# Finishing the last image of a convolution-attention kernel: six half tiles on DVE, six stores, TensorE's last terms half by half

## The chip, the cores and the metric

The kernel runs on one core of a Trainium2 chip. The metric is the device time of one execution in microseconds (us); lower is better.

Engines: TensorE (PE) multiplies matrices and sums in PSUM, VectorE (DVE) and ScalarE (ACT) work elementwise from SBUF and PSUM, GpSimd (POOL) elementwise from SBUF, and SyncE (SP) issues most of the DMA transfers.

## The reference

A batch of 32 images, each of 384 channels by 32 x 32 points (1024 points, called tokens), float32. Each image is group-normalised, multiplied by a 384 x 384 matrix, weighed per head by a softmax over the 12 heads, scaled, multiplied by a second 384 x 384 matrix, and added to the input:

```
x_n  = group_norm(x)                                  # 32 groups
w    = qkv_w @ x_n                                    # 12 heads of 32 channels
s    = sum over channels of (w / norm(w))^2           # norm over the tokens
Pi   = softmax over heads of (s * temp)
dots = sum over tokens of Pi / (sum Pi) * w^2
out  = -(w * Pi) / (1 + dots)
y    = x + out_w @ out + out_b
```

## The kernel before

An image lies in SBUF as three tiles (T = 3) of 128 partitions x 1024 points (N), one tile being a third of the channels. `X` holds four images, and the result is added into it in place; then it is stored. A PSUM bank takes 512 float32 (`BANK`), so a tile's sum in `acc` is two halves (HALVES = 2), one bank each.

Both products run in float32r in three terms: each operand is split into a high part and the remainder (UH and UL for the second product's right side, W2H and W2L for its weights), and the terms are high x high (n = 0), high x low weights (n = 1), and low x high weights (n = 2). `term` (L652) issues one such term for one of three k tiles, as one matmul per half.

The images pass through a software pipeline written out by hand: every engine has its own list of steps (`pipeline`, L322) with a loop over four images at a time and the first and last images written out. Each engine takes its instructions strictly in order, and semaphores tie the engines to each other. In the steady state, the second product of image j - 1 runs on TensorE behind the first product of image j.

The last image (31) is treated apart. The matters that the change touches are:

- TensorE, `product_by_k` (L718): for the last image the terms n = 0 and 1 run k by k for all three tiles, then the UL terms (n = 2), for which the last image uses the buffers named XH and XL. Tiles 0 and 1 take their UL terms in pairs of halves, with `m2_done` raised after each tile; tile 2 takes them half by half, with `half_ready` after the first half and `m2_done` after the second.
- DVE, `last_step` (L1065): it makes the low parts (`u_lo`, L1077), adds the tile of image 30 that ACT had copied out of PSUM (`finish_held`, L1050), then adds tile 0 of the last image whole (`finish`, L1090), half 0 of tile 1, and both halves of tile 2 (`finish_half`, L1055). Each addition raises `y_done`.
- ACT and POOL: half 1 of tile 1 is copied out of PSUM with its bias by ACT (L615) and added by POOL (L446), and then stored from ACT's queue (L618).
- SP, `store_part` (L357): it waits for a count of `y_done` and issues one store each: image 30's first two tiles, its held third tile (512 KB), then tile 0 of the last image (512 KB), half 0 of tile 1, and the halves of tile 2 (256 KB each).

Of the kernel before, what the change touches and what calls it, by code (L numbers as in the profile page):

```python
# [39 lines left out]
BANK = 512  # L40
# [43 lines left out]
def conv_attention(nc, x, qkv_w, temp, out_w, out_b, y):  # L84
# [15 lines left out]
    with ExitStack() as ctx:  # L100
# [107 lines left out]
        u_step = sem("u_step")  # L208
        tile_step = sem("tile_step")
        tile_held = sem("tile_held")  # L210
        half_ready = sem("half_ready")
        half_held = sem("half_held")
        half_added = sem("half_added")
        heads_kept = sem("heads_kept")
        heads_widened = sem("heads_widened")
        rows_spread = sem("rows_spread")
# [119 lines left out]
        @block.sync  # L336
        def _(sp):
            def load(j):
                if has(j):
                    if j.follows(2):  # L340
                        sp.wait_ge(x_loaded, j.counts(16, -16))
                    sp.dma_start(X[:, j.slot, :], j.of(x_img)).then_inc(x_loaded, 16)


            for t in range(T):
                sp.dma_start(x_tile(FIRST, t), FIRST.of(x_img)[:, t * N:(t + 1) * N]).then_inc(first_loaded[t], 16)
            sp.dma_start(raw_w1, qkv_w.rearrange("(t p) c -> p t c", t=T)).then_inc(w1_loaded, 16)
            sp.dma_start(raw_w2, out_w.rearrange("(p t) o -> p (t o)", t=T)).then_inc(w2_loaded, 16)
            for j in range(1, SLOTS):
                load(Image(j, j))  # L350

            def store(j):
                if has(j):
                    sp.wait_ge(y_done, j.counts(T, T))
                    sp.dma_start(j.of(y_img), X[:, j.slot, :]).then_inc(y_stored, 16)

            def store_part(j, begin, end, finished):  # L357

                sp.wait_ge(y_done, j.counts(T, finished))
                columns = slice(begin, end)  # L360
                sp.dma_start(j.of(y_img)[:, columns], X[:, j.slot, columns]).then_inc(y_stored, 16)

            def spread_pi(j):

                if has(j):


                    sp.wait_ge(sm_step, j.counts(SM_STEPS, SM_STEPS))
                    tiles = range(1 if by_pe(j) else 0, T)
                    for t in tiles:  # L370
                        rows = pi_dram[t * HPT:(t + 1) * HPT].rearrange("h (b q n) -> q (h b) n", b=BLOCKS, q=QUADS)
                        sp.dma_start(rows, PIT[:, t, :]).then_inc(pi_written[t], 16)
                    for t in tiles:
                        sp.wait_ge(pi_written[t], rows_moved(j, t, 16))
                        heads = pi_dram[t * HPT:(t + 1) * HPT].unsqueeze(0)\
                            .to_broadcast([D, HPT, BLOCKS * QUADS * (QUAD + 1)])
                        sp.dma_start(PIB[:, t].rearrange("p b n -> p (b n)"), heads).then_inc(pi_spread[t], 16)

            def step(i):
                if not i.follows(2):  # L380
                    spread_pi(i)
                    return
                store(i - 2)
                if has(i - 2) and has(i + 2):
                    sp.wait_ge(y_stored, (i - 2).counts(16, 16))
                    load(i + 2)
                spread_pi(i)

            step(FIRST)
            step(FIRST + 1)  # L390
            write_stats(sp, FIRST + BY_MATMUL)
            gather_stats(sp, FIRST + BY_MATMUL)
            pipeline(sp, step, 2, B - 1)
            held = Image(B - 2, B - 2)
            store_part(held, 0, (T - 1) * N, T - 1)
            store_part(held, (T - 1) * N, T * N, T)
            last = Image(B - 1, B - 1)
            store_part(last, 0, N, 1)
            store_part(last, N, N + BANK, 2)
            for h in range(HALVES):  # L400
                store_part(last, (T - 1) * N + h * BANK, (T - 1) * N + (h + 1) * BANK, T + h)
            sp.wait_ge(y_stored, (B - 2 + 2 + T + HALVES) * 16)

        @block.gpsimd
        def _(pool):

            pool.memset(identity[:], 0.0).then_inc(masks_step, 1)
            pool.memset(head_mask[:], 0.0).then_inc(masks_step, 1)
            pool.wait_ge(masks_step, 2)
            pool.affine_select(out=identity[:], in_=identity[:], compare_op=ALU.not_equal, fill=1.0, base=0,  # L410
                               pattern=[[-1, P]], channel_multiplier=1).then_inc(masks_step, 1)
            pool.wait_ge(w2_loaded, 16)
            pool.tensor_copy(mixed_w2.rearrange("p (m d h) -> p m d h", d=D, h=HPT),
                             raw_w2.rearrange("p (m h d) -> p m d h", d=D, h=HPT)).then_inc(w2_mixed, 1)

            def x_lo(j, t):
                if has(j) and j.follows(1):
                    pool.wait_ge(xn_done, j.counts(T, t + 1))
                    pool.wait_ge(xh_done, j.counts(T, t + 1))
                    pool.wait_ge(m1_done, j.counts(T))  # L420
                    pool.tensor_tensor(XL[:, t, :], XN[:, t, :], XH[:, t, :].bitcast(F32),  # L421
                                       ALU.subtract).then_inc(xl_done, 1)

            def step(i):
                for t in range(T):
                    x_lo(i + 1, t)

            pool.wait_ge(xn_done, T)
            pool.wait_ge(xh_done, T)
            pool.wait_ge(xl_done, T - 1)  # L430
            pool.tensor_tensor(XL[:, T - 1, :], XN[:, T - 1, :], XH[:, T - 1, :].bitcast(F32),
                               ALU.subtract).then_inc(xl_done, 1)
            for k in range(T):
                pool.wait_ge(w2_copied, k + 1)
                pool.tensor_tensor(W2L[:, k, :], minus_w2[:, k, :], W2H[:, k, :].bitcast(F32),
                                   ALU.subtract).then_inc(w2_lo, 1)
            step(FIRST)
            pool.wait_ge(tile_step, tile_steps(FIRST, T - 1, TILE_STEPS))
            x_lo(FIRST + 2, 0)
            pool.wait_ge(ul_done[T - 1], 1)  # L440
            x_lo(FIRST + 2, 1)
            x_lo(FIRST + 2, 2)
            pipeline(pool, step, 2, B)
            pool.wait_ge(half_held, 1)
            added = x_tile(Image(B - 1, B - 1), 1)[:, BANK:N]
            pool.tensor_tensor(added, XN[:, 1, 0:BANK], added, ALU.add).then_inc(half_added, 1)  # L446

        @block.scalar
        def _(act):
# [161 lines left out]
            act.activation(XN[:, 0, :], acc[:, T - 1, :], ACT.Identity, bias=bias[:, T - 1:T]).then_inc(tile_held, 1)  # L611
            u_hi(last, 1)
            u_hi(last, 2)
            act.wait_ge(m2_done, last.counts(T, 2))
            act.activation(XN[:, 1, 0:BANK], acc[:, 1, BANK:N], ACT.Identity, bias=bias[:, 1:2]).then_inc(half_held, 1)  # L615
            act.wait_ge(half_added, 1)
            columns = slice(N + BANK, 2 * N)
            act.dma_start(last.of(y_img)[:, columns], X[:, last.slot, columns]).then_inc(y_stored, 16)  # L618

        @block.tensor  # L620
        def _(pe):
# [96 lines left out]
            def product_by_k(j):  # L718

                for k in range(T):  # L720
                    pe.wait_ge(uh_done, j.counts(T, k + 1))
                    for t in range(T):
# [6 lines left out]
                            pe.wait_ge(w_kept, (j + 1).counts(T, t + 1))  # L729
                        for n in (0, 1):  # L730
                            term(acc[:, t, :], t, (W2H, W2L), u_tiles(j), n, k)
                for t in range(T):
                    for k in range(T):
                        if t == 0:
                            pe.wait_ge(ul_done[k], j.counts(1, 1))
                        if not (j.follows(1) and t == T - 1):
                            last = term(acc[:, t, :], t, (W2H, W2L), u_tiles(j), 2, k)
                    if not (j.follows(1) and t == T - 1):
                        last.then_inc(m2_done, 1)
                if j.follows(1):  # L740
                    for h in range(HALVES):
                        for k in range(T):
                            last = term(acc[:, T - 1, :], T - 1, (W2H, W2L), u_tiles(j), 2, k, [h])
                        last.then_inc((half_ready, m2_done)[h], 1)

            def head_sums(i):

# [80 lines left out]
        def _(dve):  # L828
# [226 lines left out]
            def finish_half(j, t, h):  # L1055

                columns = slice(h * BANK, (h + 1) * BANK)
                if (t, h) == (T - 1, 0):
                    dve.wait_ge(half_ready, 1)
                else:  # L1060
                    dve.wait_ge(m2_done, j.counts(T, t + 1))
                dve.scalar_tensor_tensor(x_tile(j, t)[:, columns], acc[:, t, columns], bias[:, t:t + 1],  # L1062
                                         x_tile(j, t)[:, columns], ALU.add, ALU.add).then_inc(y_done, 1)

            def last_step(j):  # L1065
# [3 lines left out]
                for t in range(T):  # L1069
                    u_lo(j, t)  # L1070
                finish_held(j - 1)
                finish(j, 0)
                finish_half(j, 1, 0)
                for h in range(HALVES):
                    finish_half(j, 2, h)

            def u_lo(j, t):  # L1077

# [134 lines left out]
```

## Time and profile before

| | us |
|---|---|
| median of 3 runs | 869.16 (868.57 to 869.3) |
| the profiled execution | 868.29 |
| its span, first to last instruction | 866.4 |
| TensorE busy in it | 851.6 |

The rows further on come from this one profiled execution. Times in them count from the start of the span. A line number such as L656 is that of the kernel before. The span begins and ends inside the execution; 1.9 us of its time lie outside. DVE is busy for 748.3 us, ACT for 529.3 and POOL for 232.3; these are sums over the whole span.

### The profile page before, as it was taken

The numbers are of one execution on the slowest core, as the hardware profiler recorded it, in microseconds if no ns is written. First come the engines' busy times: TensorE is split into PE (matmuls) and PEld (weight loads), VectorE is DVE, ScalarE is ACT, GpSimd is POOL, SyncE is SP. The second block draws the span as 40 slices with busy tenths as digits, with TensorE's granted clock in tenths as the row PEclk, the third lists the DMA queues.
The fourth block names the chain that finished last, engine by engine and source line by source line (L and its number), as shares of the span: only waits on it lengthen the run. The fifth ranks groups of instructions, "written<-read, shape, count | busy, mean of one in ns | idle before, by whom it ended". The sixth has DMA issues, their size and how long they took to land.

```text
span 866.4 us, 14020 instructions
## 1 busy us (share of the span) xinstructions
PE 851.6 (98%) x4302; PEld 678.6 (78%) x4302; DVE 748.3 (86%) x1391; ACT 529.3 (61%) x680; POOL 232.3 (27%) x106
## 2 busy tenths in 40 slices
PE   6999999999999999999999999999999999999997
PEld 5767787777787777787777787777887777887775
DVE  7799889899888889888898898898898888888777
ACT  4667556667555677555676556676555675556642
POOL 2432123331133331133331233321233321233300
PEclk9999999999999999999999999999999999999999
DMA  7324664544664444654535655445655446645225
GB/s 280 140 83 153 225 228 155 209 138 182 225 227 160 184 154 185 226 217 165 177 149 201 228 196 185 159 147 221 227 195 186 146 157 224 227 168 203 84 84 192
DMA packets 45535, 157.98 MB, mean 182 GB/s; under 512 B 20014, under 2 KB 24110, under 8 KB 37550
## 3 DMA queue, kind: packets, MB, share of 16 engines
q1 hardware_dynamic: 37132, 154.65, 48.6%
q10 hardware_dynamic: 8354, 2.85, 1.3%
q14 instruction: 40, 0.33, 0.1%
q8 instruction: 9, 0.15, 0.1%
HBM read 105.01 MB, written 52.47 MB: 182 GB/s over the span
## 4 chain that ended last, share of the span: by engine, by line
PE 95%; DVE 2%; DMA 1%; issue 0%; ACT 0%; ACTq 0%; DVEq 0%
PE acc L656 89%; PE spread_ps L757 5%; DMA bias<-in_L_conv_out_b 1%; DMA PIB<-pi 0%; DVE WS L990 0%; PE acc L639 0%; DVE WV L1047 0%; DMA pi<-PIT 0%; DVE X L1062 0%; DVE W1L L841 0%; DVE stats L867 0%; ACT XH L487 0%; PE spread_ps L633 0%; PE spread_ps L792 0%; ACTq L450 0%
## 5 line engine op out<-in xcount | busy, mean ns | idle before, releaser
L421 POOL TENSOR_TENSOR XL<-XN,XH 128x1024 fp32r<-128x1024 f32 x93 | 222.7, 2411 | 574.2 <-ACT XH L525 548.3
L497 ACT ACTIVATE WS<-acc 128x1024 f32<-128x1024 f32 x96 | 98.3, 1024 | 242.1 <-PE acc L656 193.4
L656 PE MATMUL acc<-XH,W1H 128*128 128x512 f32 x576 | 178.1, 390 | 1.6 <-DVE W1L L841 1.6
L656 PE MATMUL acc<-XH,W1L 128*128 128x512 f32 x576 | 177.5, 389 | 0.0
L656 PE MATMUL acc<-UH,W2H 128*128 128x512 f32 x558 | 172.7, 391 | 0.0
L656 PE MATMUL acc<-UH,W2L 128*128 128x512 f32 x558 | 172.2, 390 | 0.0
L656 PE MATMUL acc<-XL,W1H 128*128 128x512 f32 x576 | 146.3, 390 | 0.0
L656 PE MATMUL acc<-UL,W2H 128*128 128x512 f32 x558 | 145.6, 396 | 0.0
L1095 DVE SCALAR_TENSOR_TENSOR X<-acc,bias,X 128x1024 f32<-128x1024 f32 x93 | 116.3, 1276 | 33.0 <-PE acc L656 32.9
L656 PEld LDWEIGHTS acc<-UL,W2H 128*128 128x128 f32 x558 | 102.2, 188 | 32.7 <-issue 12.4
L656 PEld LDWEIGHTS acc<-XH,W1H 128*128 128x128 f32 x576 | 107.6, 188 | 25.1 <-DVE W1L L841 1.8
L990 DVE CUSTOM_DVE_ANT_0 WS<-PIB,WS 128x1024 f32<-128x1024 f32 x95 | 114.6, 1222 | 13.2 <-DMA PIB<-pi 11.6
L656 PEld LDWEIGHTS acc<-XH,W1L 128*128 128x128 f32 x576 | 108.1, 188 | 22.6
L656 PEld LDWEIGHTS acc<-XL,W1H 128*128 128x128 f32 x576 | 107.9, 188 | 22.3
L656 PEld LDWEIGHTS acc<-UH,W2H 128*128 128x128 f32 x558 | 104.9, 188 | 22.9 <-issue 0.8
L656 PEld LDWEIGHTS acc<-UH,W2L 128*128 128x128 f32 x558 | 104.9, 188 | 22.1
L867 DVE BATCH_NORM_STATS2 stats<-X 128x6 f32<-128x512 f32 x192 | 119.7, 679 | 2.5 <-DMA X<-in_x 2.5
L487 ACT ACTIVATE UH<-WV 128x1024 fp32r<-128x1024 f32 x93 | 95.0, 1055 | 39.9 <-DVE WV L1016 37.3
L515 ACT ACTIVATE XN<-X,norm 128x1024 f32<-128x1024 f32 x93 | 114.7, 1235 | 0.0
L525 ACT ACTIVATE XH<-X,norm 128x1024 fp32r<-128x1024 f32 x93 | 114.4, 1232 | 0.0
L1087 DVE TENSOR_TENSOR UL<-WV,UH 128x1024 fp32r<-128x1024 f32 x93 | 111.5, 1221 | 0.8 <-ACT UH L487 0.3
L1016 DVE SCALAR_TENSOR_TENSOR WV<-WV,dots,PIB 128x1024 f32<-128x1024 f32 x90 | 110.3, 1281 | 1.1
(110 smaller groups left out, 490.4 us busy)
## 6 DMA issues: line engine op xcount, KB each, us to landing
PIB<-pi SPq DMA_DIRECT2D x95, 528.0 KB, 5.2
X<-in_x SPq DMA_DIRECT2D x31, 1536.0 KB, 6.3
out_y<-X SPq DMA_DIRECT2D x30, 1536.0 KB, 6.5
gathered<-stats_rows ACTq DMA_DIRECT2D x28, 72.0 KB, 5.3
pi<-PIT SPq DMA_DIRECT2D x95, 16.5 KB
X<-in_x SPq DMA_DIRECT2D x3, 512.0 KB, 4.7
out_y<-X SPq DMA_DIRECT2D x1, 1024.0 KB, 5.7
out_y<-X SPq DMA_DIRECT2D x2, 512.0 KB, 2.6
```

The source lines that it names most:

```text
L421: pool.tensor_tensor(XL[:, t, :], XN[:, t, :], XH[:, t, :].bitcast(F32), ALU.subtract).then_inc(xl_done, 1)
L487: act.activation(u_tiles(j)[0][:, t, :], w_tile(j, t), ACT.Copy).then_inc(uh_done, 1)
L497: act.activation(square_tile(i, t), acc[:, t, :], ACT.Square, accum_out=sumsq[:, t:t + 1]).then_inc(squared, 1)
L515: act.activation(XN[:, t, :], x_tile(j, t), ACT.Identity, bias=shift_j, scale=rstd_j).then_inc(xn_done, 1)
L525: act.activation(XH[:, t, :], x_tile(j, t), ACT.Identity, bias=shift_j, scale=rstd_j).then_inc(xh_done, 1)
L656: last = pe.matmul(out[:, h * BANK:(h + 1) * BANK], w[:, k, m * P:(m + 1) * P], r[:, k, h * BANK:(h + 1) * BANK], start=(n == 0 and k == 0 ...
L757: last = pe.matmul(scores[q * QUAD:(q + 1) * QUAD, 0:N // QUADS], headsum[:, t, :], block_q, start=(t == 0), stop=(t == T - 1))
L867: last = dve.bn_stats(stats[:, t * HALVES + h, :], x_tile(j, t)[:, h * BANK:(h + 1) * BANK])
L990: dve.tensor_tensor_reduce(in_blocks(square_tile(j, t)), PIB[:, t, :, 0:QUAD], in_blocks(square_tile(j, t)), 1.0, 0.0, ALU.mult, ALU.add, ...
L1016: dve.scalar_tensor_tensor(in_blocks(w_tile(j, t)), in_blocks(w_tile(j, t)), dots[:, 3, t:t + 1], PIB[:, t, :, 0:QUAD], ALU.mult, ALU.mult ...
L1087: dve.tensor_tensor(low[:, t, :], w_tile(j, t), high[:, t, :].bitcast(F32), ALU.subtract).then_inc(ul_done[t], 1)
L1095: dve.scalar_tensor_tensor(x_tile(j, t), acc[:, t, :], bias[:, t:t + 1], x_tile(j, t), ALU.add, ALU.add).then_inc(y_done, 1)
```

## The change

For the last image, TensorE runs all UL terms half by half (three matmuls in a row for each half, for all three tiles) and raises one semaphore, `half_done`, after each. DVE adds all six halves, each on its own count of `half_done`. SP stores them as six stores of 256 KB, each on its own count of `y_done`. The copy on ACT, the addition on POOL and the store from ACT's queue are gone.

```diff
--- before.py
+++ after.py
@@ -208,9 +208,7 @@
         u_step = sem("u_step")
         tile_step = sem("tile_step")
         tile_held = sem("tile_held")
-        half_ready = sem("half_ready")
-        half_held = sem("half_held")
-        half_added = sem("half_added")
+        half_done = sem("half_done")
         heads_kept = sem("heads_kept")
         heads_widened = sem("heads_widened")
         rows_spread = sem("rows_spread")
@@ -395,11 +393,9 @@
             store_part(held, 0, (T - 1) * N, T - 1)
             store_part(held, (T - 1) * N, T * N, T)
             last = Image(B - 1, B - 1)
-            store_part(last, 0, N, 1)
-            store_part(last, N, N + BANK, 2)
-            for h in range(HALVES):
-                store_part(last, (T - 1) * N + h * BANK, (T - 1) * N + (h + 1) * BANK, T + h)
-            sp.wait_ge(y_stored, (B - 2 + 2 + T + HALVES) * 16)
+            for k in range(T * HALVES):
+                store_part(last, k * BANK, (k + 1) * BANK, k + 1)
+            sp.wait_ge(y_stored, (B - 2 + 2 + T * HALVES) * 16)
 
         @block.gpsimd
         def _(pool):
@@ -441,9 +437,6 @@
             x_lo(FIRST + 2, 1)
             x_lo(FIRST + 2, 2)
             pipeline(pool, step, 2, B)
-            pool.wait_ge(half_held, 1)
-            added = x_tile(Image(B - 1, B - 1), 1)[:, BANK:N]
-            pool.tensor_tensor(added, XN[:, 1, 0:BANK], added, ALU.add).then_inc(half_added, 1)
 
         @block.scalar
         def _(act):
@@ -611,11 +604,6 @@
             act.activation(XN[:, 0, :], acc[:, T - 1, :], ACT.Identity, bias=bias[:, T - 1:T]).then_inc(tile_held, 1)
             u_hi(last, 1)
             u_hi(last, 2)
-            act.wait_ge(m2_done, last.counts(T, 2))
-            act.activation(XN[:, 1, 0:BANK], acc[:, 1, BANK:N], ACT.Identity, bias=bias[:, 1:2]).then_inc(half_held, 1)
-            act.wait_ge(half_added, 1)
-            columns = slice(N + BANK, 2 * N)
-            act.dma_start(last.of(y_img)[:, columns], X[:, last.slot, columns]).then_inc(y_stored, 16)
 
         @block.tensor
         def _(pe):
@@ -729,19 +717,21 @@
                             pe.wait_ge(w_kept, (j + 1).counts(T, t + 1))
                         for n in (0, 1):
                             term(acc[:, t, :], t, (W2H, W2L), u_tiles(j), n, k)
-                for t in range(T):
-                    for k in range(T):
-                        if t == 0:
-                            pe.wait_ge(ul_done[k], j.counts(1, 1))
-                        if not (j.follows(1) and t == T - 1):
+                if not j.follows(1):
+                    for t in range(T):
+                        for k in range(T):
+                            if t == 0:
+                                pe.wait_ge(ul_done[k], j.counts(1, 1))
                             last = term(acc[:, t, :], t, (W2H, W2L), u_tiles(j), 2, k)
-                    if not (j.follows(1) and t == T - 1):
                         last.then_inc(m2_done, 1)
                 if j.follows(1):
-                    for h in range(HALVES):
-                        for k in range(T):
-                            last = term(acc[:, T - 1, :], T - 1, (W2H, W2L), u_tiles(j), 2, k, [h])
-                        last.then_inc((half_ready, m2_done)[h], 1)
+                    for t in range(T):
+                        for h in range(HALVES):
+                            for k in range(T):
+                                if t == 0:
+                                    pe.wait_ge(ul_done[k], j.counts(1, 1))
+                                last = term(acc[:, t, :], t, (W2H, W2L), u_tiles(j), 2, k, [h])
+                            last.then_inc(half_done, 1)
 
             def head_sums(i):
 
@@ -1055,10 +1045,7 @@
             def finish_half(j, t, h):
 
                 columns = slice(h * BANK, (h + 1) * BANK)
-                if (t, h) == (T - 1, 0):
-                    dve.wait_ge(half_ready, 1)
-                else:
-                    dve.wait_ge(m2_done, j.counts(T, t + 1))
+                dve.wait_ge(half_done, t * HALVES + h + 1)
                 dve.scalar_tensor_tensor(x_tile(j, t)[:, columns], acc[:, t, columns], bias[:, t:t + 1],
                                          x_tile(j, t)[:, columns], ALU.add, ALU.add).then_inc(y_done, 1)
 
@@ -1069,10 +1056,9 @@
                 for t in range(T):
                     u_lo(j, t)
                 finish_held(j - 1)
-                finish(j, 0)
-                finish_half(j, 1, 0)
-                for h in range(HALVES):
-                    finish_half(j, 2, h)
+                for t in range(T):
+                    for h in range(HALVES):
+                        finish_half(j, t, h)
 
             def u_lo(j, t):
 
```

On TensorE at the end of the program (XL are the low parts, W2H the high weights; `ul_done_0` to `ul_done_2` are raised when DVE has made a low tile), before:

```order
L656 MATMUL acc<-XL,W2H 128x512 [waits ul_done_0]
L656 MATMUL acc<-XL,W2H 128x512
L656 MATMUL acc<-XL,W2H 128x512 [waits ul_done_1]
L656 MATMUL acc<-XL,W2H 128x512
L656 MATMUL acc<-XL,W2H 128x512 [waits ul_done_2]
L656 MATMUL acc<-XL,W2H 128x512 x13
```

and in the changed kernel:

```order
L644 MATMUL acc<-XL,W2H 128x512 [waits ul_done_0]
L644 MATMUL acc<-XL,W2H 128x512 [waits ul_done_1]
L644 MATMUL acc<-XL,W2H 128x512 [waits ul_done_2]
L644 MATMUL acc<-XL,W2H 128x512 [waits ul_done_0]
L644 MATMUL acc<-XL,W2H 128x512 [waits ul_done_1]
L644 MATMUL acc<-XL,W2H 128x512 [waits ul_done_2]
L644 MATMUL acc<-XL,W2H 128x512 x12
```

Both have 18 matmuls. The low tiles are asked for by the first three instead of by the first, third and fifth, and the second half's three waits repeat those of the first.

On DVE, the last instructions of the program before (WV, XH and XL are the last image's weighed product, its high and its low part):

```order
L1047 SCALAR_TENSOR_TENSOR WV<-WV,dots,PIB 128x1024 [waits w_kept,tile_step]
L1087 TENSOR_TENSOR XL<-WV,XH 128x1024 [waits m1_done,tile_step,uh_done] x3
L1053 TENSOR_TENSOR X<-XN,X 128x1024 [waits tile_held]
L1095 SCALAR_TENSOR_TENSOR X<-acc,bias,X 128x1024 [waits m2_done]
L1062 SCALAR_TENSOR_TENSOR X<-acc,bias,X 128x512 [waits m2_done]
L1062 SCALAR_TENSOR_TENSOR X<-acc,bias,X 128x512 [waits half_ready]
L1062 SCALAR_TENSOR_TENSOR X<-acc,bias,X 128x512 [waits m2_done]
```

and in the changed kernel:

```order
L1037 SCALAR_TENSOR_TENSOR WV<-WV,dots,PIB 128x1024 [waits w_kept,tile_step]
L1073 TENSOR_TENSOR XL<-WV,XH 128x1024 [waits m1_done,tile_step,uh_done] x3
L1043 TENSOR_TENSOR X<-XN,X 128x1024 [waits tile_held]
L1049 SCALAR_TENSOR_TENSOR X<-acc,bias,X 128x512 [waits half_done] x6
L100 UNCONDITIONAL_BRANCH
```

The whole tile and three halves have become six halves, each with a wait for the same semaphore.

On SP, the last transfers before (PIB is the last image's softmax spread to all partitions; the rows of `out_y` are the stores of images 30 and 31):

```order
L377 DMA PIB<-pi 128x1x1056 [waits pi_written_2]
L361 DMA out_y<-X 128x2048 [waits y_done]
L361 DMA out_y<-X 128x1024 [waits y_done] x2
L361 DMA out_y<-X 128x512 [waits y_done] x3
L100 UNCONDITIONAL_BRANCH [waits y_stored]
```

and in the changed kernel:

```order
L375 DMA PIB<-pi 128x1x1056 [waits pi_written_2]
L359 DMA out_y<-X 128x2048 [waits y_done]
L359 DMA out_y<-X 128x1024 [waits y_done]
L359 DMA out_y<-X 128x512 [waits y_done] x6
L100 UNCONDITIONAL_BRANCH [waits y_stored]
```

One of the two stores of a whole tile has gone (that of the last image's tile 0), and there are six half stores where there were three, with the fourth on ACT's queue.

## Rows read from the trace of the kernel before

**Rows 1.** The page's first part: busy time, share of span, instructions.

```profile
span 866.4 us, 14020 instructions
PE 851.6 (98%) x4302; PEld 678.6 (78%) x4302; DVE 748.3 (86%) x1391; ACT 529.3 (61%) x680; POOL 232.3 (27%) x106
```

**Rows 2.** Chain of waits from 850: start us, us, what; its last pieces.

```profile
854.90 5.76 PE acc L656 x24
860.67 0.03 issue
860.69 2.11 DVE X L1062 x3
```

**Rows 3.** Timeline: start us, us, engine, line, instruction, count, idle before.

```profile
853.67 3.49 DVE L1087 TENSOR_TENSOR XL<-WV,XH 128x1024 fp32r<-128x1024 f32 x3
...
857.07 1.22 DVE L1053 TENSOR_TENSOR X<-XN,X 128x1024 f32<-128x1024 f32 x1
...
857.77 4.24 PE L656 MATMUL acc<-XL,W2H 128*128 128x512 f32 x18
859.33 1.28 DVE L1095 SCALAR_TENSOR_TENSOR X<-acc,bias,X 128x1024 f32<-128x1024 f32 x1 [1.04 <-PE acc L656]
860.69 0.69 ACT L615 ACTIVATE XN<-acc,bias 128x512 f32<-128x512 f32 x1 [5.84 <-PE acc L656]
860.69 2.11 DVE L1062 SCALAR_TENSOR_TENSOR X<-acc,bias,X 128x512 f32<-128x512 f32 x3
861.46 1.28 POOL L446 TENSOR_TENSOR X<-XN,X 128x512 f32<-128x512 f32 x1 [40.63 <-ACT XN L615]
862.77 0.36 ACTq L618 DMA_DIRECT2D out_y<-X  x1
```

**Rows 4.** Timeline of SP's queue in three short windows: issues of stores.

```profile
858.32 0.34 SPq L361 DMA_DIRECT2D out_y<-X  x1
...
860.64 0.33 SPq L361 DMA_DIRECT2D out_y<-X  x1
...
862.83 0.33 SPq L361 DMA_DIRECT2D out_y<-X  x1
```

**Rows 5.** DMA issues (858.32 or 860.64; 861.47; 862.77; 862.83): KB, us to landing.

```profile
out_y<-X SPq DMA_DIRECT2D x1, 512.0 KB, 2.6
...
out_y<-X SPq DMA_DIRECT2D x1, 256.0 KB, 2.5
...
out_y<-X ACTq DMA_DIRECT2D x1, 256.0 KB, 3.1
...
out_y<-X SPq DMA_DIRECT2D x1, 256.0 KB, 3.2
```

**Rows 6.** Windows: us, busy by engine, granted clock, DMA share, GB/s.

```profile
859.15:860.45 1.30, 1.30 (x7) 1.10 (x6) 1.12 (x1) 0.00 (x0) 0.00 (x0) 1.00 0.99 403
860.70:861.45 0.75, 0.75 (x5) 0.61 (x4) 0.75 (x2) 0.68 (x1) 0.00 (x0) 1.00 0.00 0
861.45:862.75 1.30, 0.56 (x3) 0.14 (x1) 1.30 (x2) 0.00 (x0) 1.28 (x1) 1.00 1.00 403
862.75:863.45 0.70, 0.00 (x0) 0.00 (x0) 0.05 (x1) 0.00 (x0) 0.00 (x0) 1.00 0.99 366
863.45:864.15 0.70, 0.00 (x0) 0.00 (x0) 0.00 (x0) 0.00 (x0) 0.00 (x0) 1.00 1.02 378
864.15:865.60 1.45, 0.00 (x0) 0.00 (x0) 0.00 (x0) 0.00 (x0) 0.00 (x0) 1.00 0.97 365
865.70:866.40 0.70, 0.00 (x0) 0.00 (x0) 0.00 (x0) 0.00 (x0) 0.00 (x0) 1.00 0.00 0
```

**Rows 7.** Single instructions of two lines: ns shortest, median, longest; first, last start.

```profile
L1062 DVE SCALAR_TENSOR_TENSOR X<-acc,bias,X x3: 749/750/750, 860.7 to 862.0; 128x512 f32<-128x512 f32 x3
...
L656 PE MATMUL acc<-XL,W2H x18: 388/389/389, 857.8 to 861.6; 128*128 128x512 f32 x18
```

**Rows 8.** Timeline of SP's queue from 812: three transfers of 128 rows.

```profile
815.08 1.72 SPq L372 DMA_DIRECT2D pi<-PIT  x3
```

## The prediction

> **What bounds the kernel now.** I read the page first: TensorE is busy for 851.6 of 866.4 us [rows 1], so for nearly the whole span only TensorE's work could move the time. The diff touches none of that: the loop and the first images are the same lines. What it touches is the last image's finish, so I went to the chain of waits near its end. There the last piece of TensorE is the 24 matmuls that run to 860.66, and after it come three half-tile additions of DVE, to 862.80 [rows 2]. The chain ends with the last instruction that does work; the 3.6 us from 862.80 to the end of the span stand in no engine row. They are stores.
>
> The timeline of that stretch gives the order of things. DVE adds the held tile of the image before at 857.07, then waits; TensorE starts the last 18 matmuls (the low parts, the diff's "UL") at 857.77 and ends them at 862.01; DVE starts the last image's tile 0, whole, at 859.33; the three halves follow at 860.69, while ACT and then POOL do the fourth half, which ACT stores from 862.77 [rows 3]. SP issues the held tile's store at 858.32, tile 0's at 860.64, and its last half at 862.83 [rows 4].
>
> The windows of the DMA show what this means for the stores. The 16 DMA engines are full from 859.15 to 860.45 (the held tile, 512 KB), idle from 860.70 to 861.45, and then full without a break until 865.60, with nothing after 865.70 [rows 6]. From 861.45 they move the last image's 1,536 KB, at 365 to 403 GB/s. So in the last microseconds the **DMA is the bound**, and it starts late: tile 0's store is issued only when the whole tile is added, 0.75 us of idle DMA after the held tile. After 865.60 there is a fixed remainder: the last landing at 862.83 + 3.2 = 866.03 [rows 4, 5] and the end at 866.4 [rows 1].
>
> **TensorE's order.** The 18 matmuls stay 18, with the same operands; only their order changes, from pairs of halves to three of one half in a row. Each lasts 389 ns [rows 7], and 18 of them take 4.24 us, so one follows another by (4.24 - 0.389)/17 = 0.2265 us [rows 3, 7]. That includes tile 2's halves, which already run three in a row into one bank, so the new order costs nothing: 862.01 stays. Half 1 is complete when its third matmul is: 857.77 + 2 x 0.2265 + 0.389 = 858.61; the others follow 0.68 us apart, and the sixth is at 862.01. The first three matmuls now need all three low tiles within 0.45 us instead of 0.9. DVE made those by 853.67 + 3.49 = 857.16 [rows 3], 0.6 us before TensorE starts, so this wait is covered; were the low tiles late, each microsecond would stand in the end in full.
>
> **DVE's six halves.** Removed: one whole tile (1.28 us) and the handover of a half to ACT (0.69) and POOL (1.28) [rows 3]. Added: three more halves of 0.75 us [rows 7]. DVE ends the held tile at 858.29 and so waits for half 1 at 858.61. After a matmul's end DVE starts some 0.04 us later (859.33 against 857.77 + 5 x 0.2265 + 0.389 = 859.29), so half 1 starts at 858.65. Three halves take 2.11 us although one lasts 0.75, so they follow 0.68 us apart, which is TensorE's own step. The six therefore start 0.68 us apart from 858.65; the sixth starts at 862.05 and ends at 862.80, as now. Were DVE's own step 0.75, it would end at 858.65 + 6 x 0.75 = 863.15, 0.35 us later; the queue below still hides nearly all of that. Behind DVE's new waits nothing else is queued.
>
> **The stores.** Each leaves 0.03 us after its addition (862.80, then 862.83) [rows 3, 4]: 859.43, 860.11, 860.79, 861.47, 862.15, 862.83. The issue holds SP for 0.33 us of each 0.68, so SP keeps up. First data come 0.82 us after the issue: 858.32 to the window that starts at 859.15, 860.64 to 861.45 [rows 4, 6]. So half 1 could start at 860.25, but the held tile occupies the DMA until 860.45. From there the six halves queue up: two halves on SP's queue take 1.40 us (862.75 to 864.15, at 366 and 378 GB/s) [rows 6], so 0.70 each, longer than the 0.68 between issues. The queue never runs dry, and the data end at 860.45 + 6 x 0.70 = **864.65** instead of 865.60: a **gain of 0.95 us**.
>
> The cost of one half on a queue that holds six of them is not in the trace, so I bound it. Dearest: the last two halves, on SP's and ACT's queues at once, take 1.45 us [rows 6], or 0.725 each; then the end is 864.80 and the gain 0.80. Cheapest: at the whole tile's 403 GB/s [rows 6] a half takes 0.65 us and the queue would be through at 864.35; but the sixth half can't end before its own issue allows, 862.83 + 0.82 + 0.70 = 864.35 either, so no gain above 1.25. I take 0.70, as it was measured on the same queue with the same size. All else after the data (landing, end of span) I leave as it is: the last data to the span's end is 0.8 us in both.
>
> In the profiled execution, 868.29 us with a span of 866.4, this makes 867.34. The three runs have their median at 869.16, 0.87 above the profiled one, and I take the gain from that: **868.2 us**. That is 0.11%, and a measurement of this kernel tells about 0.2% (1.74 us) from no change, so it counts as "within 0.2%".
>
> **A rule that speaks against the change.** Three SP stores of the last image follow each other without idle DMA between them [rows 6], and three transfers of 128 rows of another kind are issued by SP within 1.72 us [rows 8], so a store's fixed delay lies beside the data of the one before. The Trainium skill, page "DMA: Bandwidth & Descriptors", section "Rules for kernel authors", asks for at least 1 MiB per DMA for full bandwidth, and its section on the anatomy of one DMA fits 2.0 us plus the bytes at 436 GB/s per DMA (for the path issued by GpSimd). If that were paid in series, six halves would take an estimated 6 x 2.6 = 15.6 us, an end some 9 us later. The windows above don't bear this out for SP's queue.
>
> **Rivals.**
> *The last half's own path decides.* If the queue drains faster than 0.68 us a half, the end is 864.35 and the time 869.16 - 1.25 = 867.9. For: 0.65 at whole tiles' rate. Against: three measured pairs at 0.70 to 0.725.
> *No gain.* The last half leaves SP at 862.83 in both kernels, and its landing took 3.2 us [rows 5]. If those 3.2 us are a property of the last store and not of the queue ahead of it, the end stays: 869.2. Against: a 512 KB store with the DMA free before it lands after 2.6 us, a half after 2.5 [rows 5].
> *Slower: delays in series.* If SP's queue doesn't start a store's preparation before the one ahead is through, each half costs 0.82 + 0.70 = 1.52 us, and six from 859.43 end at 868.55, 2.95 us late: 872.1. It decides from a gap of (865.60 - 864.65)/5 = 0.19 us between stores. For: six stores in a row on this queue are not in the trace, and the present ones had long lain issued when their turn came. Against: rows 6 and 8, as above.
> *The change doesn't do what it says.* The first half would have to wait for more than its three matmuls. The instruction orders leave no such wait, so I give it nothing of its own.
>
> **How the numbers follow.** Forecast (gain 0.8 to 1.0) 0.60; last half's path (867.9) 0.20; no gain (869.2) 0.14; in series (872.1) 0.03; the rest, 0.03, is spread between runs, which lie 0.73 us apart before (868.57 to 869.3). No case reaches a gain of 1.74 us, so faster by over 0.2% is left to spread alone: 0.04. Slower by over 0.2% is the case in series: 0.03. Within 0.2%: 0.93. The range takes in the three likeliest cases, 867.9 to 869.2, and half the spread of the runs below: 867.5 to 869.2.
>
> **What would show it.** In the profile after: six DVE halves from 858.65 (relative to a TensorE start of the low parts at 857.77) 0.68 us apart; TensorE's 18 matmuls still 4.24 us; no idle DMA between the held tile and the first half; data until about 864.65; and some 1.8 us from the last issue at 862.83 to the last data. Wrong if the DMA shows idle windows between halves (the case in series), if data end at 864.35 after such gaps (the path), if the first half starts with tile 0's old time, or if data end earlier and the span doesn't (no gain).

## The result and the profile after

| | before, us | after, us |
|---|---|---|
| median of 22 runs each | 868.56 | 867.5 |
| profiled execution | 868.29 | 867.45 |
| its span | 866.4 | 865.6 |

The ratio is 0.9987, with a 95% interval of 0.9982 to 0.9993: the change makes the kernel faster, by 0.13%. The prediction had 868.2 us, a gain of 0.11%, and put that down as no change.

The timeline of the profile after, from 857 to the last instruction, has the same columns as [rows 3]:

```profile
857.24 1.22 DVE L1043 TENSOR_TENSOR X<-XN,X 128x1024 f32<-128x1024 f32 x1
...
857.92 4.24 PE L644 MATMUL acc<-XL,W2H 128*128 128x512 f32 x18
858.49 4.82 SPq L359 DMA_DIRECT2D out_y<-X  x7
858.80 4.15 DVE L1049 SCALAR_TENSOR_TENSOR X<-acc,bias,X 128x512 f32<-128x512 f32 x6 [0.34 <-PE acc L644]
```

TensorE's 18 matmuls take 4.24 us as in [rows 3]. DVE waits 0.34 us for the first half, starts it 0.88 us after TensorE began the low terms, and ends the sixth at 862.95. From 857.92 that is 5.03, exactly what [rows 3] give for the third half of before (862.80 from 857.77). The gain is not here; counted from the start of these matmuls, both engines end when they ended.

The windows of the profile after (us, busy time by engine, granted clock, DMA share, GB/s) cover the held tile, the last image's six halves in three pairs, and what follows:

```profile
859.30:860.60 1.30, 1.30 (x7) 1.10 (x6) 1.30 (x3) 0.00 (x0) 0.00 (x0) 1.00 1.00 400
860.60:862.00 1.40, 1.40 (x7) 0.94 (x6) 1.40 (x3) 0.00 (x0) 0.00 (x0) 1.00 1.01 379
862.00:863.40 1.40, 0.16 (x1) 0.00 (x0) 0.95 (x2) 0.00 (x0) 0.00 (x0) 1.00 1.01 380
863.40:864.80 1.40, 0.00 (x0) 0.00 (x0) 0.00 (x0) 0.00 (x0) 0.00 (x0) 1.00 0.96 367
864.90:865.60 0.70, 0.00 (x0) 0.00 (x0) 0.00 (x0) 0.00 (x0) 0.00 (x0) 1.00 0.00 0
```

The idle window of [rows 6] (860.70 to 861.45) is gone. The first half's data follow the held tile's at once, each pair of halves takes 1.40 us, and the data end at 864.80, where before they ended at 865.60. The two executions do not start the tail at the same time, so the measure used from here on is the **tail**: from TensorE's start of the low terms (the 18 matmuls on the low parts) to the end of the stores' data. Before it is 865.60 - 857.77 = 7.83 us, after 864.80 - 857.92 = 6.88: 0.95 shorter.

The landing is quicker too. In the DMA issues from 862 to 863.2 of the profile after (KB, us to landing), the last two halves land after 2.3 us, where [rows 5] have 3.1 and 3.2. Less is queued ahead of them: the data end 864.80 - 862.98 = 1.82 us after SP's last issue, where before it was 865.60 - 862.83 = 2.77. The landing and the issue are:

```profile
out_y<-X SPq DMA_DIRECT2D x2, 256.0 KB, 2.3
```

```profile
862.98 0.33 SPq L359 DMA_DIRECT2D out_y<-X  x1
```

### The profile page after: what moved, and what is told of

It is laid out like the page before. It is cut to its first block, busy times and chain, and to the rows that moved or that the text cites. A ratio compares the mean times of both kernels' runs of the same rounds, so it can differ in the third digit from the quotient of the medians.

```text
span 865.6 us, 14021 instructions
## 1 busy us (share of the span) xinstructions
PE 851.8 (98%) x4302; PEld 678.8 (78%) x4302; DVE 748.8 (87%) x1393; ACT 528.9 (61%) x679; POOL 231.2 (27%) x105
## 4 chain that ended last, share of the span: by engine, by line
PE 94%; DVE 3%; DMA 1%; issue 1%; ACT 0%; ACTq 0%; DVEq 0%
PE acc L644 88%; PE spread_ps L747 5%; DVE WS L980 1%; DMA bias<-in_L_conv_out_b 1%; DMA PIB<-pi 0%; DVE X L1049 0%; DVE WV L1037 0%; PE acc L627 0%; DVE UL L1073 0%; DMA pi<-PIT 0%; DVE W1L L831 0%; DVE stats L857 0%; ACT XH L480 0%; ACT UH L480 0%; DVE dots L1032 0%
```

## Experiments

Theory A is that of the prediction: the DMA bounds the tail, and the change starts the last image's data earlier. The tails that it gives were worked out for each kernel ahead of its run. Each measured tail is read from one profile; the two profiles of the changed kernel differ by 0.06 us (6.88 and 6.82).

**TensorE's order of before, the rest changed.** Of the changed kernel, only the last image's low terms and DVE's count differ:

```diff
-for h in range(HALVES):
-    for k in range(T):
-        ... term(acc[:, t, :], t, (W2H, W2L), u_tiles(j), 2, k, [h])
-    last.then_inc(half_done, 1)
+for k in range(T):
+    ... term(acc[:, t, :], t, (W2H, W2L), u_tiles(j), 2, k)
+last.then_inc(half_done, 1)
...
-dve.wait_ge(half_done, t * HALVES + h + 1)
+dve.wait_ge(half_done, t + 1)
```

> TensorE's order of before for the low terms (pairs of halves, one signal per tile), with the six halves on DVE and the six stores of the changed kernel. Measure: from TensorE's start of the low terms to the end of the stores' data; 7.83 us before, 6.88 in the changed kernel. Theory A (the DMA is the bound and starts earlier): the first half is added only 1.56 us after the start, stored at 2.34, data from 3.16, six halves of 0.70 end at 7.36, so half of the gain stays: 0.47 us, ratio to before 0.9995. Theory B (the gain comes from dropping the handover to ACT and POOL and ACT's queue at the end): 6.88 as in the changed kernel, ratio 0.9988.

The timeline and then the windows of this kernel:

```profile
858.24 4.24 PE L644 MATMUL acc<-XL,W2H 128*128 128x512 f32 x18
...
859.80 4.13 DVE L1048 SCALAR_TENSOR_TENSOR X<-acc,bias,X 128x512 f32<-128x512 f32 x6 [1.03 <-PE acc L644]
```

```profile
861.05:861.40 0.35, 0.35 (x3) 0.29 (x2) 0.35 (x2) 0.00 (x0) 0.00 (x0) 1.00 0.00 0
861.40:865.60 4.20, 1.08 (x5) 0.56 (x3) 2.53 (x4) 0.00 (x0) 0.00 (x0) 1.00 1.00 375
865.70:866.40 0.70, 0.00 (x0) 0.00 (x0) 0.00 (x0) 0.00 (x0) 0.00 (x0) 0.61 0.00 0
```

The first half starts 1.56 us after the low terms, the DMA idles again behind the held tile, and six halves take 4.20 us. The tail is 865.60 - 858.24 = 7.36, as theory A has it: in the tails, the order on TensorE carries half of the gain (0.48 us), the six halves with their six stores the other half. ACT and POOL are out of the finish here as well, so dropping the handover does not bring the whole gain (theory B). It need not bring any of it: the first data start 3.16 us after the low terms, where before it was 861.45 - 857.77 = 3.68, and that is more than the 0.47 us by which the tail is shorter. A kernel that keeps the handover and takes the new order was not run. Median 868.08, ratio 0.9995 (0.9986 to 1.0004); by its time alone this kernel can't be told from the one before.

**Whole tiles stored.** Three stores in place of six (SP's last wait, left out here, counts three accordingly):

```diff
-for k in range(T * HALVES):
-    store_part(last, k * BANK, (k + 1) * BANK, k + 1)
+for t in range(T):
+    store_part(last, t * N, (t + 1) * N, (t + 1) * HALVES)
...
```

> The changed kernel with three stores of a whole tile in place of six of a half. Measure as from the start of the low terms to the end of the data (7.83 before, 6.88 changed). Theory A: first store at 2.34, data from 3.16; the last tile is issued at 5.06 and needs 0.82 + 1.30, so the end is 7.18: a gain of 0.65 us, ratio 0.9993. Rival C (each store has a fixed price on the queue, so fewer are better): not above 6.88, ratio 0.9988 or lower.

```profile
857.87 4.24 PE L644 MATMUL acc<-XL,W2H 128*128 128x512 f32 x18
```

```profile
860.72:861.02 0.30, 0.30 (x3) 0.25 (x2) 0.30 (x2) 0.00 (x0) 0.00 (x0) 1.00 0.00 0
861.05:865.10 4.05, 1.06 (x5) 0.56 (x3) 1.85 (x3) 0.00 (x0) 0.00 (x0) 1.00 0.96 386
865.30:866.00 0.70, 0.00 (x0) 0.00 (x0) 0.00 (x0) 0.00 (x0) 0.00 (x0) 1.00 0.00 0
```

Whole tiles move a little faster (4.05 us for the image against 4.20), but start later and leave 0.30 us of the DMA idle. The tail is 7.23, theory A's 7.18 nearly; a price per store that would favour fewer (rival C) is not seen. Median 867.84, ratio 0.9993 (0.9984 to 1.0002).

**Two queues.** Every second half is stored from ACT's queue; SP's loop, left out here, keeps the other three:

```diff
...
+for k in range(1, T * HALVES, 2):
+    act.wait_ge(y_done, last.counts(T, k + 1))
+    columns = slice(k * BANK, (k + 1) * BANK)
+    act.dma_start(last.of(y_img)[:, columns], X[:, last.slot, columns]).then_inc(y_stored, 16)
```

> The changed kernel with the odd halves (second, fourth, sixth) stored from ACT's queue. Measure as from the start of the low terms to the end of the data (7.83 before, 6.88 changed). Theory A: the same 16 DMA engines move the same bytes, 0.70 to 0.725 us a half, so 6.88 to 7.05, ratio 0.9988 to 0.9990. Theory B: the last store is on ACT's queue again, so much of the 0.95 us goes: 7.4 to 7.8, ratio 0.9995 or more.

```profile
857.93 4.24 PE L648 MATMUL acc<-XL,W2H 128*128 128x512 f32 x18
```

```profile
860.60:864.80 4.20, 1.58 (x7) 0.96 (x6) 2.37 (x4) 0.00 (x0) 0.00 (x0) 0.94 1.00 376
```

The tail is 864.80 - 857.93 = 6.87 with one queue or two, and the last half on ACT's queue costs nothing. Median 867.48, ratio 0.9988 (0.9979 to 0.9997).

**The held tile added by POOL, early.** POOL instead of DVE adds the held tile, as soon as ACT has copied it, and its store is issued well before the first half's (SP's part, which waits for `held_added`, is left out here):

```diff
...
+pool.wait_ge(tile_held, 1)
+kept = x_tile(Image(B - 2, B - 2), T - 1)
+pool.tensor_tensor(kept, XN[:, 0, :], kept, ALU.add).then_inc(held_added, 1)
...
-finish_held(j - 1)
```

> The changed kernel with the held tile of the image before added by POOL, which is idle there, as soon as ACT has copied it (about 8 us before DVE adds it now), and stored then. Measure as from the start of the low terms to the end of the data (6.88 changed). Theory A: the held tile's 512 KB no longer stand in the queue ahead of the first half; its data start at 2.48 and six halves end at 6.68, just above the last half's own path (6.58): 0.2 us less than the changed kernel, ratio to before 0.9986 or 0.9985. If the store ahead does not matter: 6.88. A price could come at DVE or TensorE if POOL's addition slows DVE's chain for the second and third tile; then the start of the low terms moves, up to 1 us.

The tail did as theory A says: 868.70 - 861.97 = 6.73 us (6.68 forecast). But the median is 870.72, ratio 1.0021 (1.0012 to 1.003), and the low terms start 3.8 us late, where I had allowed up to 1 us. The timeline shows where (start us, us, engine, line, instruction, idle before):

```profile
849.74 1.28 DVE L1042 SCALAR_TENSOR_TENSOR WV<-WV,dots,PIB 128x1024 f32<-128x1024 f32 x1
...
850.26 3.01 POOL L444 TENSOR_TENSOR X<-XN,X 128x1024 f32<-128x1024 f32 x1 [29.46 <-ACT XN L609]
...
850.94 3.41 DVE L985 CUSTOM_DVE_ANT_0 WS<-PIB,WS 128x1024 f32<-128x1024 f32 x1
...
857.53 0.74 PE L649 MATMUL acc<-XH,W2H 128*128 128x512 f32 x2 [2.35 <-ACT XH L485]
...
861.97 4.29 PE L649 MATMUL acc<-XL,W2H 128*128 128x512 f32 x18
```

DVE's instruction on tile 2, which takes 1.22 us in the profile after, takes 3.41 beside POOL's addition. The third high tile comes 2.2 us late, TensorE idles 2.35 us, and then its granted clock falls. These are two windows after that pause, and the window of the last image's data:

```profile
858.00:860.00 2.00, 2.00 (x8) 1.59 (x7) 1.80 (x2) 0.00 (x0) 0.00 (x0) 0.64 0.00 0
860.00:862.00 2.00, 2.00 (x7) 1.54 (x6) 0.00 (x0) 0.00 (x0) 0.00 (x0) 0.51 0.00 0
864.50:868.70 4.20, 1.77 (x8) 1.13 (x6) 2.56 (x4) 0.00 (x0) 0.00 (x0) 1.00 1.00 374
```

A granted clock of 0.51 is the lower of TensorE's two levels, 1.2 GHz. From the third high tile to the low terms TensorE takes 861.97 - 857.53 = 4.44 us, where the profile before has 857.77 - 854.90 = 2.87 [rows 2, 3]: 1.6 us more. The two prices, 2.2 and 1.6 us, make up the 3.8 us by which the low terms start late (861.97 against 857.77, less 0.37 for a later start of the whole execution). The eleven runs of this kernel fall into two groups, four at 869.18 to 869.58 us and seven at 870.68 to 871.82, and the profiled execution (871.38) is one of the upper group. The lower group would fit executions that pay DVE's 2.2 us without the fall of the clock, but none of them was profiled, so this is not shown.

**The held tile early on DVE, without POOL.** `finish_held` stands ahead of the low tiles:

```diff
+finish_held(j - 1)
 for t in range(T):
     u_lo(j, t)
-finish_held(j - 1)
```

> The changed kernel with the same addition of the held tile on DVE, but ahead of the three low tiles instead of behind them, so no POOL. Measure: from TensorE's start of the low terms to the end of the stores' data (6.88 us in the changed kernel, 7.83 before). Theory A (the held tile's 512 KB stand in the queue ahead of the first half): the held store's data are through before the first half is stored; the third low tile comes 0.12 us late for the first half, so halves start 0.12 later and the end is 2.60 + 6 x 0.70 = 6.80, or 6.70 if the last half's own path decides: 0.1 to 0.2 us less than the changed kernel. Theory D (what cost the kernel with POOL's addition was moving the held tile, not POOL): the low terms start late again, by 1 us or more, and the time is above before. Theory E (POOL's addition held DVE's second-tile instruction of two SBUF inputs): that instruction is back at 1.23 us, DVE's chain is as in the changed kernel, time 0.998 to 0.9990 of before.

The timeline and the windows of this kernel:

```profile
850.37 1.22 DVE L980 CUSTOM_DVE_ANT_0 WS<-PIB,WS 128x1024 f32<-128x1024 f32 x1
...
854.67 3.49 DVE L1073 TENSOR_TENSOR XL<-WV,XH 128x1024 fp32r<-128x1024 f32 x3
...
857.66 4.48 PE L644 MATMUL acc<-XL,W2H 128*128 128x512 f32 x18
```

```profile
855.60:857.00 1.40, 1.40 (x8) 1.14 (x7) 1.40 (x3) 0.00 (x0) 0.00 (x0) 1.00 0.92 375
857.10:860.30 3.20, 3.20 (x15) 2.37 (x14) 2.61 (x4) 0.00 (x0) 0.00 (x0) 1.00 0.00 0
860.35:864.57 4.22, 1.79 (x8) 1.13 (x7) 2.58 (x4) 0.00 (x0) 0.00 (x0) 0.96 0.99 372
```

DVE's instruction is back at 1.22 us (theory E, not D). The held tile's data are through at 857.00, yet the tail is 864.57 - 857.66 = 6.91, not the 6.70 to 6.80 forecast. TensorE's low terms now take 4.48 us in place of 4.24, since the third low tile comes late, 0.24 us and not the 0.12 that I had worked out. The first half's data start 860.35 - 857.66 = 2.69 us after the low terms, as in the changed kernel (860.60 - 857.92 = 2.68). What the queue gains, the wait takes. Median 867.45, ratio 0.9988 (0.9979 to 0.9997), against 867.51 for the changed kernel on the same chip: no difference.

**POOL late.** The same addition on POOL, but only once DVE has made the low tiles, and its store behind the first half's (SP's part is left out here):

```diff
...
 pool.wait_ge(tile_held, 1)
+pool.wait_ge(ul_done[T - 1], (B - 1) + 1)
```

> POOL adds the held tile, but only after DVE has made the low tiles, so beside DVE's six halves, which read one input from PSUM and one from SBUF; the held store is issued behind the first half's. Theory A: the DMA now starts with the first half at 2.48 us after TensorE's start of the low terms and has 1.30 more in its queue, so the data end at 2.48 + 6 x 0.70 + 1.30 = 7.98 (6.88 changed, 7.83 before), ratio to before 1.0002. Theory E (only DVE's instructions with two SBUF inputs are held by POOL): DVE's halves stay at 0.75 us and 0.68 apart, and POOL's addition takes 2.4 us. If POOL holds any DVE instruction: a half of 2 us or more, end at 9 or later.

```profile
857.08 2.40 POOL L446 TENSOR_TENSOR X<-XN,X 128x1024 f32<-128x1024 f32 x1 [36.82 <-DVE XL L1074]
857.53 4.24 PE L651 MATMUL acc<-XL,W2H 128*128 128x512 f32 x18
858.41 4.15 DVE L1051 SCALAR_TENSOR_TENSOR X<-acc,bias,X 128x512 f32<-128x512 f32 x6 [1.48 <-PE acc L651]
```

```profile
860.00:865.50 5.50, 1.77 (x8) 1.13 (x6) 2.56 (x4) 0.00 (x0) 0.00 (x0) 1.00 1.00 381
```

POOL's addition takes 2.40 us, and DVE's six halves beside it 4.15, as in the profile after. So POOL does not hold DVE as such; it held the instruction with two inputs from SBUF and not those with one from PSUM. These runs have only that one instruction starting beside POOL with both inputs in SBUF, so they do not separate its inputs from its kind. POOL's own time speaks for the inputs: the early addition took 3.01 us against 2.40 here, and it started at 850.26, while DVE's instruction before (L1042, with WV and PIB in SBUF) ran until 851.02. The tail is 865.50 - 857.53 = 7.97 (7.98 forecast): with the DMA idle until the first half, the held tile's 1.30 us come on top. The median is 868.2, ratio 0.9997 (0.9988 to 1.0006), where 1.0002 was expected; that lies within the interval.

The Trainium skill, page "SBUF — State Buffer", section "SBUF: two separate sides", has GpSimd and VectorE share a port pair that one instruction holds to its end, against VectorE instructions with two SBUF inputs; the 3.41 us beside POOL, the 1.22 without it and the unmoved halves agree.

**The changed kernel again.**

> The changed kernel itself, on the chip of the two others, for comparison: 6.88 us from the start of the low terms to the end of the data; ratio to before 0.9985 to 0.9991, an interval of about 0.0009 to either side, so wide that this many runs alone may or may not leave 1 out.

```profile
858.40 4.24 PE L644 MATMUL acc<-XL,W2H 128*128 128x512 f32 x18
```

```profile
861.05:865.22 4.17, 1.59 (x8) 0.97 (x6) 2.38 (x4) 0.00 (x0) 0.00 (x0) 1.00 1.01 376
```

The tail is 865.22 - 858.40 = 6.82; median 867.51, ratio 0.9989 (0.998 to 0.9998).

| kernel | tail expected, us | tail measured | median | ratio to before |
|---|---|---|---|---|
| before | | 7.83 | 868.56 | |
| changed | 6.88 | 6.88 | 867.5 | 0.9987 |
| TensorE's old order | 7.36 | 7.36 | 868.08 | 0.9995 |
| tiles stored | 7.18 | 7.23 | 867.84 | 0.9993 |
| two queues | 6.88 to 7.05 | 6.87 | 867.48 | 0.9988 |
| held tile on POOL, early | 6.68 | 6.73 | 870.72 | 1.0021 |
| held tile early on DVE | 6.70 to 6.80 | 6.91 | 867.45 | 0.9988 |
| held tile on POOL, late | 7.98 | 7.97 | 868.2 | 0.9997 |

Each ratio is to runs of the kernel before taken beside that kernel, with medians of 868.40 to 868.56. None of these beats the changed kernel by more than its interval.

## Why the prediction was right or wrong

**Wrong: what the gain counts as.** The step that failed is "a measurement of this kernel tells about 0.2% (1.74 us) from no change". It turned a gain of 0.11% into no change, and gave "within 0.2%" a chance of 0.93 and faster by more than that 0.04; no row stood behind it. What the runs showed in its place is a finer scale: 22 runs of each kernel left an interval 0.0011 wide, so 0.06% to either side of 0.9987, and 1 is outside of it. The size does lie within 0.2%, but the kernel is faster. What I should have asked is how far the spread of single runs (868.07 to 869.54 before, 867.02 to 868.58 after) shrinks over many of them. A gain of 0.95 us with a floor of 0.80 from the rows was a forecast of "faster" and should have been stated as one.

**Mis-sized: the base.** The forecast hung its gain on 869.16, the median of three runs; 22 runs have 868.56. Of the 0.7 us between 868.2 and 867.5, this term makes 0.6: with 868.56 under it, the sum gives 867.6. From the profiled execution the same sum gave 867.34, and the profiled execution after has 867.45. Because of the base the low end of the range, 867.5, is where the median came to lie.

**Right: the bound.** From the first data on, the DMA bounds the tail, not TensorE. Seven rows of the table have a tail worked out ahead from when the data start, how much is queued and what a store's data take; six of the measured tails lie within 0.05 us of it. The held tile early on DVE does not, because of a wait on TensorE that I had sized too small.

**Right: TensorE's order.** 18 matmuls in 4.24 us, half by half or in pairs; three in a row into one bank cost nothing.

**Right: DVE's halves.** They start 0.88 us after the low terms (forecast 858.65 - 857.77 = 0.88) and six take 4.15 (forecast 862.80 - 858.65 = 4.15).

**Right: 0.70 a half, no gaps.** Three pairs at 1.40 us. The rival in which delays add up in series is out: the queue never ran dry, and the six halves took 4.20 us, not the 15.6 that the prediction estimated for fixed parts paid in series. So is the one in which the last store keeps its 3.2 us to land (2.3 measured). The rival in which the last half's own path decides did not come in the changed kernel.

**Not foreseen.** The prediction priced POOL's part only as something removed. That POOL beside DVE's chain can cost more than the whole gain was seen only in the experiment.

## What to carry to other kernels

When compute ends in a burst of stores, look for the last idle window of the DMA: in this kernel the end is the start of the last unbroken stretch plus its bytes at the queue's rate, and a smaller first store moves that start, as long as every later store is issued before its turn. Compare tails of single traces from an event inside the kernel, and ask how many runs will be averaged before a small computed gain is called no change. Before work is handed to POOL, see which of DVE's instructions run at that time and how many of their inputs are in SBUF.

## What the runs showed that I had not expected

With the held tile on POOL early, a pause of 2.35 us of TensorE was followed by two windows of 2 us at a granted clock of 0.64 and 0.51; DVE's 2.2 us thus became 3.8 us at the start of the low terms.

Most of the spread between the profiled executions arises at the start. These are the chain's pieces of an early stretch of 22 matmuls (start us, us, what) in the profiles of TensorE's old order, of the late POOL, and of the changed kernel again, in this order; before, it starts at 18.45:

```profile
19.05 5.03 PE acc L644 x22
```

```profile
18.24 5.03 PE acc L651 x22
```

```profile
19.23 5.03 PE acc L644 x22
```

They lie up to 0.99 us apart, as much as the whole gain. From there to the low terms, these profiles and those of the two main kernels differ by 0.24 us at most (839.17 to 839.41). The kernel with TensorE's old order has the span of before, 866.4 us, though its tail is 0.47 us shorter: it began 0.60 us later. Why the start varies so was not tried.
